# Group statistics with PSUM operands, and the next image's first maxima transposed into the accumulator's bank

### What does this kernel compute?

```python
# layer 0
xn  = group_norm(x, 32 groups) * gamma + beta        # mean and variance over 16 channels x 1024 positions
q, k, v = xn @ wq.T + bq, xn @ wk.T + bk, xn @ wv.T + bv
probs = softmax((q / 64**0.25) @ k.T)                # per head, 1024 x 1024
out = layer_norm(probs @ v @ wo.T + bo) * ln_gamma + ln_beta
x = out + x
# layer 1
xn  = group_norm(x, 32 groups) * scale + bias
q, k, v = split(qkv_w @ xn + qkv_b)
probs = softmax(q @ k.T / 64**0.5)
x = proj_w @ (probs @ v) + proj_b + x
```

### What does the change do?

The group means, the deviations, their squares and the sums are written to PSUM, in columns of `work_ps` beside the matmul's result, so that each small operation (except the additions' final targets) has an operand there; the mean and the deviations are also written to SBUF, where later operations read them. The four subtractions per `g_dev` become two operations on all 16 columns. `work_ps` is held until the fourth (instead of the first) and the sixth (instead of the fifth) step of the statistics.

The first unit's transposed maxima of the next image go to `acc_ps`. They are issued before the last value tile, and in layer 0 before the last token tile is turned; ScalarE takes them before its last `ln_affine`. The maxima of tile 6 move up by one place. The waits for the last value tile and the last output at the body's start move into `products`.

```diff
-BEHIND = {0: 0, 1: 1, 2: 2, 3: 3, 4: 4, 5: 5, 7: 6, 8: 7}
+V_BEHIND = {0: 0, 1: 1, 2: 2, 3: 3, 4: 4, 5: 5, 7: 6}
 def key_half(u, s):
...
         g_dev = sb("g_dev", [P, CT * PARTS])
-        g_sq = sb("g_sq", [P, CT * PARTS])
         g_exp = sb("g_exp", [P, CT * PARTS])
-        g_sum = sb("g_sum", [P, CT])
         g_var = sb("g_var", [P, CT])
...
             def group_means(i):
                 pe.wait_ge(bn_done.sem, bn_done.at(i, CT))
-                fill_work((gn_step, gn_step.at(i, 1)))
+                fill_work((gn_step, gn_step.at(i, 4)))
                 pe.matmul(work_ps[:, 0:CT * PARTS], group_mean, part_means, start=True, stop=True)\
...
             def group_vars(i):
                 pe.wait_ge(gn_step.sem, gn_step.at(i, 4))
-                fill_work((gn_step, gn_step.at(i, 5)))
+                fill_work((gn_step, gn_step.at(i, 6)))
                 pe.matmul(work_ps[:, 0:CT * PARTS], group_mean, g_exp[:, :], start=True, stop=True)\
...
             def max_rows(i, u):
                 pe.wait_ge(max_both.sem, max_both.at(i, u + 1))
-                fill_work((m_done, m_done.at(i, u + 1)))
+                if u:
+                    fill_work((m_done, m_done.at(i, u + 1)))
+                else:
+                    pe.wait_ge(ctx_raw.sem, ctx_raw.at(i, 0))
+                rows = work_ps if u else acc_ps
                 for it in range(QUERY_TILES):
-                    mm = pe.transpose(work_ps[0:D + 1, columns_of(it)], neg_max[:, it, :], identity)
+                    mm = pe.transpose(rows[0:D + 1, columns_of(it)], neg_max[:, it, :], identity)
                 mm.then_inc(mt_acc.sem, 1)
-            def products(i, u, jt):
+            def products(i, layer, u, jt):
...
                 pe.wait_ge(exp_done.sem, exp_done.at(i, max(KT * u + jt - 1, 0)))
+                if u == 0 and jt < 2:
+                    pe.wait_ge(v_done.sem, v_done.at(i, KT - 1 + jt))
+                    if jt == 0:
+                        last_out = y_done if layer == 0 else out_done
+                        pe.wait_ge(last_out.sem, last_out.at(i, 0))
                 if jt == 0:
...
-            def score_step(i, u, s):
+            def score_step(i, layer, u, s):
                 first, second = 2 * s, 2 * s + 1
-                products(i, u, first)
+                products(i, layer, u, first)
                 if s:
                     less_max(i, u, first)
-                products(i, u, second)
+                products(i, layer, u, second)
                 if s == 0:
...
             def body(i, layer, following):
                 more = following is not None
-                work_user[:] = [(m_done, m_done.at(i, 1))]
-                pe.wait_ge(v_done.sem, v_done.at(i, KT))
-                last_out = y_done if layer == 0 else out_done
-                pe.wait_ge(last_out.sem, last_out.at(i, 0))
+                work_user[:] = [(ln_done, ln_done.at(i if layer == 0 else B, 0)), (l_taken, l_taken.at(i, 0)),
+                                (k_low_done, k_low_done.at(i, 1))]
                 for u in range(UNITS):
...
                             max_step(i, u + 1, 2 * s)
-                        score_step(i, u, s)
+                        score_step(i, layer, u, s)
                         if not last:
...
                     q_tile(i + 1, following, 1)
-                for n in range(OUT_TILES + 1):
-                    if n < OUT_TILES:
-                        out_tile(i, layer, n, more)
-                    if more and n in BEHIND:
-                        max_step(i + 1, 0, BEHIND[n])
-                        v_tile(i + 1, following, BEHIND[n])
+                for n in range(OUT_TILES):
+                    out_tile(i, layer, n, more)
+                    if more:
+                        max_step(i + 1, 0, n)
+                        if n in V_BEHIND:
+                            v_tile(i + 1, following, V_BEHIND[n])
                     if layer == 0 and n >= 1:
...
                     max_rows(i + 1, 0)
+                    v_tile(i + 1, following, KT - 1)
+                if layer == 0:
+                    token_turn(i, OUT_TILES - 1)
...
             def take_max(i, u):
...
                 act.wait_ge(s_acc.sem, s_acc.at(i, max(KT * (u - 1), 0)))
-                nc.scalar.activation(m_rows[0:D + 1, u % 2, :], work_ps[0:D + 1, :], ACT.Copy).then_inc(m_done.sem, 1)
+                nc.scalar.activation(m_rows[0:D + 1, u % 2, :], (work_ps if u else acc_ps)[0:D + 1, :], ACT.Copy).then_inc(m_done.sem, 1)
             def exp_step(i, u, jt):
...
                 if layer == 0:
-                    for n in range(OUT_TILES):
+                    for n in range(OUT_TILES - 1):
                         ln_affine(i, n)
...
                     take_max(i + 1, 0)
+                if layer == 0:
+                    ln_affine(i, OUT_TILES - 1)
...
+            PART = CT * PARTS
+            sums_ps, mean_ps = work_ps[:, 0:PART].rearrange("p (c g) -> p c g", g=PARTS), work_ps[:, PART:PART + CT]
+            dev_ps = work_ps[:, 2 * PART:3 * PART].rearrange("p (c g) -> p c g", g=PARTS)
+            def by_part(values):
+                return values.rearrange("p (c g) -> p c g", g=PARTS)
             def group_deviation(i):
...
                 dve.wait_ge(gn_coef.sem, gn_coef.at(i, 0))
-                nc.vector.tensor_reduce(g_mean[:, :], work_ps[:, 0:CT * PARTS].rearrange("p (c g) -> p c g", g=PARTS),
-                                        AX_X, ALU.add).then_inc(gn_step.sem, 1)
+                nc.vector.tensor_reduce(mean_ps, sums_ps, AX_X, ALU.add)
+                nc.vector.tensor_reduce(g_mean[:, :], sums_ps, AX_X, ALU.add).then_inc(gn_step.sem, 1)
                 dve.wait_ge(gn_step.sem, gn_step.at(i, 1))
-                for ct in range(CT):
-                    op = nc.vector.tensor_scalar(g_dev[:, PARTS * ct:PARTS * ct + PARTS],
-                                                 part_means[:, PARTS * ct:PARTS * ct + PARTS],
-                                                 g_mean[:, ct:ct + 1], None, ALU.subtract)
-                op.then_inc(gn_step.sem, 1)
+                means = mean_ps[:, :, None].broadcast_to([P, CT, PARTS])
+                nc.vector.tensor_tensor(dev_ps, by_part(part_means), means, ALU.subtract)
+                nc.vector.tensor_tensor(by_part(g_dev[:, :]), by_part(part_means), means, ALU.subtract)\
+                    .then_inc(gn_step.sem, 1)
                 dve.wait_ge(gn_step.sem, gn_step.at(i, 2))
-                nc.vector.tensor_tensor(g_sq[:, :], g_dev[:, :], g_dev[:, :], ALU.mult).then_inc(gn_step.sem, 1)
+                nc.vector.tensor_tensor(dev_ps, dev_ps, by_part(g_dev[:, :]), ALU.mult).then_inc(gn_step.sem, 1)
                 dve.wait_ge(gn_step.sem, gn_step.at(i, 3))
-                nc.vector.scalar_tensor_tensor(out=g_exp[:, :], in0=part_squares, scalar=float(PARTS) / T,
-                                               in1=g_sq[:, :], op0=ALU.mult, op1=ALU.add).then_inc(gn_step.sem, 1)
+                nc.vector.scalar_tensor_tensor(out=by_part(g_exp[:, :]), in0=by_part(part_squares),
+                                               scalar=float(PARTS) / T, in1=dev_ps, op0=ALU.mult, op1=ALU.add)\
+                    .then_inc(gn_step.sem, 1)
             def group_variance(i):
                 dve.wait_ge(gn_var_acc.sem, gn_var_acc.at(i, 1))
-                nc.vector.tensor_reduce(g_sum[:, :], work_ps[:, 0:CT * PARTS].rearrange("p (c g) -> p c g", g=PARTS),
-                                        AX_X, ALU.add).then_inc(gn_step.sem, 1)
+                nc.vector.tensor_reduce(mean_ps, sums_ps, AX_X, ALU.add).then_inc(gn_step.sem, 1)
                 dve.wait_ge(gn_step.sem, gn_step.at(i, 5))
-                nc.vector.tensor_scalar(g_var[:, :], g_sum[:, :], EPS, None, ALU.add).then_inc(gn_step.sem, 1)
+                nc.vector.tensor_scalar(g_var[:, :], mean_ps, EPS, None, ALU.add).then_inc(gn_step.sem, 1)
             def split_x(i, ct, tile):
...
                             add_residual(i, layer, n)
-                    if more and n in BEHIND:
-                        row_max(i + 1, 0, BEHIND[n])
-                        if BEHIND[n] == MAXES - 1:
+                    if more and n < MAXES:
+                        row_max(i + 1, 0, n)
+                        if n == MAXES - 1:
                             both_halves(i + 1, 0)
-                        take_v(i + 1, following, BEHIND[n])
+                        if n in V_BEHIND:
+                            take_v(i + 1, following, V_BEHIND[n])
+                    if more and n == OUT_TILES:
+                        take_v(i + 1, following, KT - 1)
                     if layer == 0 and n >= 2:
...
```

### What did one profiled run look like?

The page is one execution under the profiler, slowest core; times in us unless marked ns, Lnnn a source line. Parts: engine busy times, 40 slices in busy tenths (PEclk is TensorE's granted clock), DMA queues, the critical chain, the costliest instruction groups (busy, mean ns, idle before and its releaser), DMA issues.

```text
span 4321.9 us, 60534 instructions
## 1 busy us (share of the span) xinstructions
PE 4152.4 (96%) x21312; PEld 2351.6 (54%) x21312; DVE 2568.9 (59%) x3118; ACT 1640.4 (38%) x2069; POOL 2411.4 (56%) x1162
## 2 busy tenths in 40 slices
PE   8999999999999999999899999999999999999999
PEld 5555555555555555555455555555555555555554
DVE  5665666656566565666666556465564655646554
ACT  3434424344244352434434334243341434424243
POOL 3646736457265572755636547374573646736375
PEclk9999999999999999999999999999999999999999
DMA  2011010110100101001110010101001010010101
GB/s 80 20 35 38 18 50 20 32 38 20 50 20 26 44 20 50 20 24 60 32 59 25 30 40 20 49 20 38 31 20 49 20 47 32 10 54 15 49 1 35
DMA packets 108766, 145.48 MB, mean 34 GB/s; under 512 B 6848, under 2 KB 72512, under 8 KB 108224
## 3 DMA queue, kind: packets, MB, share of 16 engines
q1 hardware_dynamic: 108480, 141.51, 10.3%
HBM read 107.93 MB, written 33.55 MB: 33 GB/s over the span
## 4 chain that ended last, share of the span: by engine, by line
PE 89%; DVE 4%; issue 3%; ACT 3%; POOL 1%; DMA 0%; ACTq 0%; DVEq 0%; SPq 0%; POOLq 0%
PE acc_ps L499 21%; PE scores_ps L470 14%; PE work_ps L395 14%; PE scores_ps L526 10%; PE scores_ps L437 9%; PE max_ps L450 8%; PE scores_ps L477 5%; PE scores_ps L395 3%; PE work_ps L507 3%; PE work_ps L458 2%; DVE xn L783 1%; DVE half_max L816 1%; DVE g_dev L764 1%; ACT x_in L629 1%; ACT e L659 1%
## 5 line engine op out<-in xcount | busy, mean ns | idle before, releaser
L1008 POOL TENSOR_TENSOR e_sum<-e_sum,e 128x1024 f32<-128x1024 f32 x768 | 1868.3, 2433 | 440.6 <-ACT e L659 400.3
L816 DVE TENSOR_REDUCE half_max<-max_ps 128x2 f32<-128x1024 f32 x1024 | 1252.9, 1224 | 911.6 <-PE max_ps L450 910.5
L659 ACT ACTIVATE e<-scores_ps 128x1024 f32<-128x1024 f32 x1024 | 997.2, 1022 | 724.6 <-PE scores_ps L477 708.3
L499 PE MATMUL acc_ps<-e,v 128*64 128x512 f32 x4096 | 1017.3, 618 | 0.0
L1005 POOL TENSOR_TENSOR e_sum<-e 128x1024 f32<-128x1024 f32 x128 | 306.9, 2398 | 973.8 <-ACT e L659 973.8
L395 PE MATMUL work_ps<-xn,wqk 128*128 128x512 f32 x2496 | 639.7, 404 | 9.9 <-DVE xn L783 9.9
L450 PE MATMUL max_ps<-k_high,q_high 64*128 64x512 f32 x2048 | 478.9, 463 | 124.5 <-DVE half_max L816 84.7
L395 PEld LDWEIGHTS work_ps<-xn,wqk 128*128 128x128 f32 x2496 | 455.9, 190 | 190.7 <-issue 91.3
L499 PEld LDWEIGHTS acc_ps<-e,v 128*64 128x64 f32 x4096 | 252.6, 138 | 476.0 <-issue 452.6
L450 PEld LDWEIGHTS max_ps<-k_high,q_high 64*128 64x128 f32 x2048 | 195.6, 187 | 540.3 <-issue 303.9
L829 DVE RECIPROCAL inv_sum<-inv_sum 128x128 f32<-128x128 f32 x512 | 450.9, 920 | 59.8 <-ACT inv_sum L671 59.8
(11 more groups left out here) (83 smaller groups left out, 3345.5 us busy)
## 6 DMA issues: line engine op xcount, KB each, us to landing
x_in<-middle SPq DMA_DIRECT2D x64, 512.0 KB, 3.4
x_in<-in_x SPq DMA_DIRECT2D x56, 512.0 KB, 3.6
x_res<-in_x SPq DMA_DIRECT2D x64, 256.0 KB, 3.1
middle<-y_out SPq DMA_DIRECT2D x64, 256.0 KB, 2.5
x_res<-middle SPq DMA_DIRECT2D x64, 256.0 KB, 3.2
out<-y_out SPq DMA_DIRECT2D x64, 256.0 KB, 2.0
heads_out<-in_x SPq DMA_DIRECT2D x4, 512.0 KB, 6.1
wo<-in_wo SPq DMA_DIRECT2D x2, 1024.0 KB, 8.0
```

The source lines that it names most:

```text
L499: mm = pe.matmul(acc_ps[OWN[head], :], v[:, jt, at:at + D], e[:, jt % RING, head, :], start=jt == 0, stop=jt == KT - 1)
L659: nc.scalar.activation(e[:, jt % RING, :, :], scores_ps[:, 2 * (jt % 2):2 * (jt % 2) + 2, :], ACT.Exp)\
L816: nc.vector.tensor_reduce(half_max[:, half, it, :], max_ps[:, :, :], AX_X, ALU.max, negate=True)\
L1008: nc.gpsimd.tensor_tensor(total, total, new, ALU.add).then_inc(sum_done.sem, 1)
```

### How fast was the old version?

| What | Value |
|---|---|
| median of 3 runs | 4327.94 us |
| the profiled execution: own time, span | 4323.7 us, 4321.9 us |
| mean granted TensorE clock | 0.981 of full speed |
| busy: PE, DVE, POOL, ACT | 4152.4, 2568.9, 2411.4, 1640.4 us |
| PE idle ahead of max_ps L450, until DVE half_max L816 | 84.7 us, 41 times |
| PE idle ahead of max_ps L450, "issue" | 38.4 us, 12 times |
| DVE g_dev L764 | x64, mean 748 ns |
| DVE g_sq L769 | x16, mean 1201 ns |
| DVE g_exp L771 | x16, mean 2003 ns |
| DVE g_var L779 | x16, mean 1017 ns |
| granted clock, 3974 to 3980 us and 330 to 340 us | 0.62, 0.67 |

### What was expected?

The prediction took TensorE, busy for 96% of the span, to bound the kernel, so only idle and lower-clock stretches could be won. Its terms: 4328 - 100 (statistics) - 36 (change of image) + 4 = about 4196 us, between 4172 and 4232 us.

### Faster or slower?

The kernel now needs 2.9% less time.

The changed kernel takes 4200.52 us (median of 4 runs, 4197.27 to 4201.58) against 4327.32 us before: 126.8 us less, a ratio of 0.9705 with a 95% interval of 0.9694 to 0.9717.

A forecast was written before the change was run, and what follows sets the result against it.

The forecast's parts named there:

- Six short operations in place of a long chain: Group statistics in 15 of 16 images: six VectorE operations of about 0.2 us, 1.4 us together, causing no wait.
- 100 us from the statistics: Group statistics, 15 images: TensorE's 4.4 us idle and 2.3 us at the lower clock go, 100 us in all.
- The idle part: Group statistics: TensorE's idle 4.4 us behind the late row maximum goes in each of 15 images.
- The clock's part: Matmuls after the statistics' wait: 2.3 us more than at full clock, won back in each of 15 images.
- 36 us less 4 from the change of image: Change of image: 13.5 + 7 + 15 = 36 us won, 4 us back for maxima coming late in layer 0.
- ScalarE's wait: Change of image in layer 0: last maxima's wait for ScalarE to empty the bank goes, 13.5 us over eight images.
- the time given back: Layer 0: maxima may come 0.5 us late behind VectorE's token work, 4 us back.
- The gap at the loop's end: TensorE's gap, 3.53 us in layer 0 and 2.53 us in layer 1, should shrink by 1 us in seven images.
- the following stretch should keep its clock, 15 us: Matmuls after the loop-end gap, 4.54 us against layer 1's 2.53 us: about 2.2 us won, seven times, 15 us.
- The rival, that one operand left in SBUF keeps VectorE waiting, about 4370 us: Statistics chain: 2.3 us more in each of 15 images, nothing won at boundaries, about 4370 us; chance of slower 0.02.

### Why was the prediction right in its sum, and where its terms were off?

**The main cause.** The kernel went from 4327.3 to 4200.5 us chiefly because VectorE's group statistics no longer stand behind GpSimd. With only the statistics changed it took 4214.2 us against 4325.9 us, 111.7 us less. Before, the last subtraction, the squaring and the final sum (`g_exp`) had only SBUF operands and were each held, in nearly every image, until the running GpSimd operation had ended (2.26 us for the final sum); the next row maximum came about 5 us late, and TensorE idled for 4.4 us in each of 15 images. TensorE's wait for the maxima fell from 84.7 to 19.8 us. When GpSimd's operations beside the statistics were cut to 4 columns, with VectorE's work as before, the same operations took 0.18 to 0.22 us. The Trainium skill says the same in "SBUF — State Buffer", section "Who interferes with whom": a VectorE instruction with two SBUF inputs contends with a GpSimd instruction that reads SBUF, one with at most one, outside the two-port modes, doesn't. The traces agree: the final sum, started about 0.21 us into GpSimd's addition, took 2219 ns at the median with two inputs in SBUF and its result in PSUM, and 176 ns with one input in SBUF and its result in SBUF. The variance's operation (`g_var`) had one input, in SBUF, and still took 1129 ns before, 170 ns with GpSimd's operations cut and 162 ns with its input in PSUM; whether it falls under the exception of the two-port modes no run here shows.

**Six short operations in place of a long chain: right.** Forecast 1.4 us together, measured 0.96 us, and no wait of TensorE behind them in any of the 15 images.

**100 us from the statistics: the mechanism was right, the clock's share too small.** The idle part was put at 15 x 4.4 = 66 us and measured at 65 us. The clock's part was worked out as 15 x 2.3 = 34 us; TensorE's busy time fell by 43.5 us with only the statistics changed. The 2.3 us came from one image, in which the granted clock over the 6 us behind the wait was 0.61. Over all fifteen it was 0.55 on average, by an estimate 2.7 us in each and 41 us together. So about 7 of the missing 9 us lay in the choice of that image.

**36 us less 4 from the change of image: the clock term was wrong.** Alone this part measured 21.8 us. ScalarE's wait went as forecast (13.5 us), and the time given back was near the forecast 4 us: 2.6 us in front of the maxima and 2.0 us at the change of layer. The gap at the loop's end was forecast to shrink by 1 us in seven images of layer 0, 7 us. It shrank by 6.3 us, but only 4.1 us of that lay in layer 0, which has six such gaps; the rest came in layer 1, where nothing was forecast, so that the sum fits by luck. The step "the following stretch should keep its clock, 15 us" failed. It rested on one change of image in layer 0, 4.54 us after a gap of 3.53 us at the low clock, and one in layer 1, 2.53 us after a gap of 2.53 us at full clock (the two differ by 2.0 us, taken as 2.2). Two instances can't carry that. In layer 1 of the kernel before three of the six gaps, about 2.7 us each, are followed by a stretch at the low clock (granted clock 0.72 over 6 us) and three by full clock. In layer 0, with the change of image alone, the gaps came down to 2.9 to 3.2 us and the clock still dropped behind all six: 0.72 over the 6 us behind each, against 0.52 to 0.63 before. By an estimate from these clocks that gave back about 6 us, not 15; TensorE's busy time in the whole fell by 2.9 us, and where the rest went wasn't followed up.

**The rival, that one operand left in SBUF keeps VectorE waiting, about 4370 us: wrong.** The trace of the kernel before already excluded it, by `k_low`'s operation with one tensor input in SBUF and one in PSUM, which took 749 to 753 ns in all of its 112 executions of this form, most of them beside a GpSimd operation.

**What the prediction overlooked.** It put the whole gain down to PSUM. With the same operations written to SBUF the kernel took 4242.1 us, so two wide subtractions in place of four narrow ones had already won 62 of the 104 us between 4304.1 us (change of image alone) and 4200.5 us: they finish before GpSimd's addition begins. Placement in PSUM without the wide operations wins about 98 us (4206.1 us with eight narrow subtractions). So the two gains overlap and don't add up. That the sum came out within 5 us is in part luck: the errors of the terms, 12 us too little for the statistics and 10 us too much for the change of image, nearly cancel.

### What carries over to other kernels?

Where VectorE and GpSimd work side by side, look for small VectorE operations with a duration far above their minimum; one that reads two SBUF tensors waits for the rest of a running GpSimd operation, here up to 2.4 us, however few columns it has. Moving one input to spare PSUM columns removes that, moving only the result doesn't. Look at operations of one SBUF tensor too: `g_var` took 1129 ns in place of 162. Then ask who stands behind the chain: here 5 us of delay on an engine that is busy for 59% of the span cost TensorE 4.4 us and some low clock in each image. And take what the clock costs behind a gap from all of its instances, not from one pair.

### What did the runs show of the hardware that was not expected?

- Which of the two is held hangs on nanoseconds. With the same operations in SBUF, the product of two SBUF tensors started 2 to 9 ns behind the start of GpSimd's addition in 14 images. In nine of them (2 to 5 ns) it took 174 to 176 ns and the addition 2.44 us; in five (5 to 9 ns) it took 2.41 us, until the addition had ended, and the addition 2.39 us.
- The low clock behind the gap at a loop's end isn't a function of the gap alone: in layer 1 it came three times of six in the kernel before, behind gaps of 2.74, 2.67 and 2.76 us and not behind 2.65, 2.73 and 2.53 us. It came three times of six in the kernel after, with 2.4 us on average, and six times of six, with 2.05 to 2.69 us, in the kernel whose final sum reads two SBUF tensors. What tells these cases apart wasn't tested.
- The gap at the loop's end, in which TensorE waits for nothing that the profile shows, comes to 18.3 us over six turns of the loop in layer 0 and 14.3 us over six in layer 1 after the change, 32.6 us in all. It is now larger than any other wait of TensorE.
